# Four stage functions of an eight-stage network: the next turn's front is issued between the steps of this turn's back

**Profiler page.** How to read it: one execution, slowest core, us unless ns; L and a number is a source line. 1 busy time by engine, 2 the same in 40 slices (tenths; PEclk the granted TensorE clock), 3 DMA queues, 4 the chain that set the end, 5 groups by cost and what they waited for, 6 DMA issues and landing times. The chain is left out here.

```text
span 9837.8 us, 154520 instructions
## 1 busy us (share of the span) xinstructions
PE 8183.8 (83%) x54586; PEld 5781.8 (59%) x54586; DVE 6622.6 (67%) x13044; ACT 5750.0 (58%) x10023; POOL 1404.2 (14%) x1289
## 2 busy tenths in 40 slices
PE   6788887998887888788889996488887888779985
PEld 5666665776663444444566774366665666557664
DVE  7999997775447989899822224577755666557763
ACT  6777776776336777777634333255544555347763
POOL 0000000000220000000011111144421344110001
PEclk8888888999998998889989997699999999889997
DMA  0000000000001211111200000000000000000000
GB/s 29 0 0 0 0 0 4 0 0 9 0 0 42 78 73 70 70 70 70 97 18 0 0 0 2 6 0 0 0 4 7 0 0 0 4 7 0 0 3 17
DMA packets 54615, 167.14 MB, mean 17 GB/s; under 512 B 8074, under 2 KB 31200, under 8 KB 37728
## 3 DMA queue, kind: packets, MB, share of 16 engines
q1 hardware_dynamic: 54496, 165.56, 4.8%
HBM read 157.13 MB, written 8.42 MB: 17 GB/s over the span
## 5 line engine op out<-in xcount | busy, mean ns | idle before, releaser
L1920 ACT ACTIVATE l1a_bond<-l1a_bond,l1a_pos 128x512 f32<-128x512 f32 x1024 | 654.3, 712 | 263.6 <-DVE l1a_bond L1661 261.0
L820 ACT ACTIVATE l1f_hT<-l1f_pH,l1f_b 128x512 f32<-128x512 f32 x512 | 351.8, 687 | 522.1 <-PE l1f_pH L768 513.2
L1661 DVE TENSOR_TENSOR l1a_bond<-l1a_a_bond,l1a_b_bond_in 128x2048 f32<-128x2048 f32 x256 | 585.5, 2287 | 33.1 <-DVE l1a_prod L1617 18.0
L395 DVE TENSOR_TENSOR_SCAN l0a_state<-l0a_decay,l0a_drive 128x1024 f32<-128x1024 f32 x256 | 584.2, 2282 | 34.0 <-ACT l0a_decay L581 34.0
L1665 DVE TENSOR_TENSOR l1a_dmg<-l1a_a_dmg,l1a_b_dmg 128x2048 f32<-128x2048 f32 x256 | 584.7, 2284 | 0.0
L1739 PEld LDWEIGHTS l1a_p<-l1a_prod,ident 128*128 128x128 f32 x4096 | 486.6, 198 | 156.2 <-issue 79.2
L2366 POOL TENSOR_TENSOR l2t_inv<-l2t_n,minus_half 128x16 f32<-128x16 f32 x128 | 420.0, 3281 | 1025.4 <-DVE l2t_n L2271 1025.2
L494 PE MATMUL l0a_pY<-l0a_prod,ident 128*128 128x256 f32 x2048 | 564.6, 426 | 1.1 <-DVE l0a_prod L400 1.1
L1739 PE MATMUL l1a_p<-l1a_prod,ident 128*128 128x128 f32 x4096 | 505.8, 284 | 60.4 <-DVE l1a_prod L1617 51.4
L776 PEld LDWEIGHTS l1f_pY<-l1f_w,l1f_hT 128*128 128x128 f32 x4096 | 496.0, 200 | 75.4 <-issue 38.3
L575 ACT ACTIVATE l0a_dta<-l0a_dt,l0a_floor,l0a_a_neg 128x255 f32<-128x255 f32 x1024 | 528.6, 591 | 3.6 <-DVEq L352 3.6
(11 more groups left out here) (472 smaller groups left out, 19641.9 us busy)
## 6 DMA issues: line engine op xcount, KB each, us to landing
l1a_window<-val_rows SPq DMA_DIRECT2D x128, 1024.0 KB, 4.6
val_rows<-l1a_val SPq DMA_DIRECT2D x32, 128.0 KB, 1.9
out<-rows SPq DMA_DIRECT2D x1, 4096.0 KB, 15.9
l1f_w<-L_ffn_W SPq DMA_DIRECT2D x1, 2048.0 KB
l2t_wqkv<-L_ffn_wqkv SPq DMA_DIRECT2D x2, 768.0 KB, 4.4
l0a_w_conv<-L_attn_conv_w SPq DMA_DIRECT2D x1, 1024.0 KB, 5.1
l0a_pick<-bc_pick SPq DMA_DIRECT2D x1, 1024.0 KB, 6.9
l0f_w<-L_ffn_w SPq DMA_DIRECT2D x1, 1024.0 KB, 7.0
```

Source lines behind the costliest of these rows:

```text
L395: chain.link(eng.tensor_tensor_scan(out=state[k][:, :, :].rearrange("p g s -> p (g s)"), data0=decay[k][:, :, :].rearrange("p g s -> p (g ...
L1661: eng.tensor_tensor(bond[b % RING][:, :, :, :], windows_of(a_bond, b), b_bond_in[:, half, :, :].unsqueeze(1).to_broadcast([P, BATCH, SEQS, ...
L1920: ins = eng.activation(bond[b % RING][:, j, :, :], bond[b % RING][:, j, :, :], ACT.Gelu, bias=pos[:, k:k + 1])
```

**Old kernel.**

- time, median of 3: 9840.55 us
- profiled execution: time, span: 9839.38 us, 9837.8 us
- TensorE matmul (PE) busy: 8183.8 us (83%)
- VectorE (DVE) busy: 6622.6 us (67%)
- ScalarE (ACT) busy: 5750.0 us (58%)
- GpSimd (POOL) busy: 1404.2 us (14%)
- mean granted TensorE clock: 0.92 of full speed

**Task.**

```python
# l0f (its second half), l1f: experts, top 2 of 8, gates = softmax of the two
y = sum_e gate[e] * (gelu(x @ W1[e] + b1[e]) @ W2[e] + b2[e])   # hidden 256 (l0f, no biases) and 512 (l1f)
# l2a: linear attention, 16 heads of 8
q, k = l2norm(x @ Wq), l2norm(x @ Wk); v = (x @ Wv) * factor
y = (q @ (k.T @ v)) @ Wo                                       # k.T @ v within a head
# l2f: two layers, each a local attention (unchanged) and then, on token-shifted rows h
h = layernorm(h) * lg + lb; a, g = split(h @ w1 + b1); x = x + (a * gelu(g)) @ w2 + b2
# l3f: dense feed-forward
y = gelu(x @ w1 + b1) @ w2 + b2                                # hidden 512
```

**Change tried.** Each stage peels its first and last turns and gives the loop's turn both this turn's back and the next turn's front. In the experts the next turn's transposes and routing run beside experts 2 to 7; a second copy `xT_route` feeds the router, and gates are made in `gates_next` and copied. In the linear attention `y` moves from the bank of `pT` to that of `pM`. The gated feed-forward has three `pA` and three `gelu` buffers instead of two each, and its matmuls back to rows come one turn later. The last feed-forward has a `pY` of its own and issues one lane's back beside the other lane's hidden layer. The two `v` products of a lane, and likewise the two additions of `b2`, become one instruction. Cut to the queues that set the order:

```diff
 # experts, TensorE
+                def turn(i, more):
+                    eng.wait_ge(S.xT_ready, i + 1)
+                    hidden(i, 0)
+                    hidden(i, 1)
                     for e in range(E):
                         back_to_rows(i, e)
                         if e + 2 < E:
                             hidden(i, e + 2)
+                        if more and e == 2:
+                            S.front_transpose(eng, i + 1, 0, pX)
+                        elif more and e == 3:
+                            route_logits(i + 1)
+                        elif more and has_bias and e == 6:
+                            turn_gates(i + 1)
+                        elif more and has_bias and e == 7:
+                            biases(i + 1)
 # experts, ScalarE, after the Gelus of expert e
+                        if more and e == 4:
+                            rows_to_route(i + 1)
+                        if more and e == E - 1:
+                            rows_to_experts(i + 1)
+                            if has_bias:
+                                turned_gates(i + 1)
 # experts, VectorE, after adding expert e
+                        if more and e == 0:
+                            S.front_stats(eng, chain, i + 1, 0)
+                        elif more and e == 1:
+                            S.front_apply(eng, i + 1, 0)
+                        elif more and e == 4:
+                            route_first(i + 1)
+                        elif more and e == 5:
+                            route_second(i + 1)
 # linear attention, VectorE (kv, norm and residual of turn i unchanged)
+                def turn(i, more):
+                    normed(i)
+                    if more:
+                        rows_stats(i + 1)
...
+                    if more:
+                        rows_apply(i + 1)
...
+                    if more:
+                        squares_and_values(i + 1)
 # linear attention, TensorE, behind the matmul to oT, and behind that to y
+                    if more:
+                        rows(i + 1)
...
+                    if more:
+                        project(i + 1)
 # gated feed-forward, TensorE
+                def turn(i, before, two_before, more, two_more):
+                    eng.wait_ge(S.xT_ready, i + 1)
+                    if before is not None:
+                        eng.wait_ge(gelu_ready, before * GLU + GLU)
+                        eng.wait_ge(gated_ready, before * GLU + 1)
+                    hidden(i, 0)
+                    if before is not None:
+                        back(before, two_before)
+                    hidden(i, 1)
+                    if more:
+                        S.front_transpose(eng, i + 1, 0, pX)
+                    eng.wait_ge(gelu_ready, i * GLU + 1)
+                    hidden(i, 2)
+                    if two_more:
+                        shift(i + 2)
 # last feed-forward, TensorE
+                def turn(i, before, two_before, more):
+                    hidden(i, 0)
+                    if before is not None:
+                        back(before, two_before, 1)
+                    if more:
+                        eng.wait_ge(S.xT_ready, S.nth(i, 1))
+                        rows(i + 1)
+                    hidden(i, 1)
+                    back(i, before, 0)
 # last feed-forward, ScalarE, behind the Gelus of lane n
+                        if more:
+                            S.front_copy(eng, i + 1, n, pT[n][:, 0:SEQ])
```

More of the change, by code:

```diff
@@ L665, in _, with route_first @@
                 ins.then_inc(weights_ready, 1)
[L667 to L671, removed]
+                def route_first(i):
                     eng.wait_ge(logits_in_psum, i + 1)
@@ L723, in _ @@
                 eng.sem_inc(y_used, 2)
-                front(0)
+                S.front_stats(eng, chain, 0, 0)
+                S.front_apply(eng, 0, 0)
+                route_first(0)
+                route_second(0)
+                take_gates(0)
                 chain.restart()
                 with eng.Fori(0, S.turns - 1) as i:
-                    turn(i, lambda: front(i + 1))
-                turn(S.turns - 1, lambda: None)
+                    turn(i, True)
+                turn(S.turns - 1, False)
             @block.gpsimd
@@ L740, in turn @@
                                       below_top[:, :, :], ALU.pow).then_inc(expd_ready, 1)
-                    between()
+                ahead(0)
+                chain.restart()
+                with eng.Fori(0, S.turns - 1) as i:
+                    ahead(i + 1)
                     S.back_rstd_step(eng, chain, i, 0)
                     chain.restart()
[L745 to L749, removed]
+                S.back_rstd_step(eng, chain, S.turns - 1, 0)
             @block.tensor
@@ L792, in turn @@
                             hidden(i, e + 2)
[L793 to L806, removed]
+                        if more and e == 2:
[6 more added lines that the diff above has]
+                            biases(i + 1)
+                S.front_transpose(eng, 0, 0, pX)
+                route_logits(0)
+                if has_bias:
+                    turn_gates(0)
+                    biases(0)
+                with eng.Fori(0, S.turns - 1) as i:
+                    turn(i, True)
+                turn(S.turns - 1, False)
             @block.scalar
@@ L811, in _, with rows_to_route, rows_to_experts, turned_gates @@
                 eng.wait_ge(weights_ready, 1)
-                with eng.Fori(0, S.turns) as i:
-                    S.front_copy(eng, i, 0, pX[:, :])
+                def rows_to_route(i):
+                    eng.wait_ge(S.xt_in_psum, i + 1)
+                    eng.copy(xT_route[:, :], pX[:, :]).then_inc(route_xT_ready, 1)
+                def rows_to_experts(i):
+                    eng.copy(S.xT[0][:, :], pX[:, :]).then_inc(S.xT_ready, 1)
+                def turned_gates(i):
+                    eng.wait_ge(gT_in_psum, i + 1)
+                    eng.copy(gT[:, :], pL[0:E, :]).then_inc(gT_ready, 1)
+                def turn(i, more):
                     for e in range(E):
@@ L821, in _ @@
                                            bias=b1[:, k:k + 1] if has_bias else 0.0).then_inc(h_ready, 1)
-                            if has_bias and e == 2 and c == FC - 1:
-                                eng.wait_ge(gT_in_psum, i + 1)
-                                eng.copy(gT[:, :], pL[0:E, :]).then_inc(gT_ready, 1)
+                        if more and e == 4:
+                            rows_to_route(i + 1)
+                        if more and e == E - 1:
+                            rows_to_experts(i + 1)
+                            if has_bias:
+                                turned_gates(i + 1)
+                rows_to_route(0)
+                rows_to_experts(0)
+                if has_bias:
+                    turned_gates(0)
+                with eng.Fori(0, S.turns - 1) as i:
+                    turn(i, True)
+                turn(S.turns - 1, False)
         S.clear_semaphores()
@@ L2023, in _ @@
                         S.back_residual(eng, chain, i, n, y[n])
+                    if more:
+                        squares_and_values(i + 1)
                     chain.restart()
+                rows_stats(0)
+                rows_apply(0)
+                squares_and_values(0)
+                chain.restart()
+                with eng.Fori(0, S.turns - 1) as i:
+                    turn(i, True)
+                turn(S.turns - 1, False)
             @block.gpsimd
@@ L2028, in _, with rows, turn @@
                 chain = Chain(eng, S.p_chain)
-                with eng.Fori(0, S.turns) as i:
+                def rows(i):
                     for n in range(2):
                         S.front_rstd(eng, chain, i, n)
+                def turn(i, more):
+                    if more:
+                        rows(i + 1)
                     for n in range(2):
@@ L2034, in _ @@
                     chain.restart()
+                rows(0)
+                chain.restart()
+                with eng.Fori(0, S.turns - 1) as i:
+                    turn(i, True)
+                turn(S.turns - 1, False)
             @block.tensor
@@ L2038, in _, with rows, project @@
                 eng.wait_ge(weights_in, 64)
-                with eng.Fori(0, S.turns) as i:
+                def rows(i):
                     for n in range(2):
-                        S.front_transpose(eng, i, n, pT[n][:, 0:256])
+                        S.front_transpose(eng, i, n, pT[n][:, 0:SEQ])
+                def project(i):
                     for n in range(2):
@@ L2065, in _ @@
                         ins.then_inc(y_in_psum, 1)
+                    if more:
+                        project(i + 1)
+                rows(0)
+                project(0)
+                with eng.Fori(0, S.turns - 1) as i:
+                    turn(i, True)
+                turn(S.turns - 1, False)
             @block.scalar
@@ L2086, in _ @@
```

(183 more changed lines are left out.)

132 lines of the change are left out of this document (67 added, 65 removed).

**After the run.** The changed kernel takes 9347.67 us (median of 4, 9346.61 to 9350.38) against 9839.69 us for the kernel before in the same comparison: a ratio of 0.95, 95% interval 0.9484 to 0.9516, or 492 us less. The profiled execution's span is 9345.0 us at a mean granted TensorE clock of 0.93 (0.92 before).

The account below looks back on a forecast made before the run. Serial chains within a turn were taken as the bound, with expert stages nearer TensorE; stage gains of 80, 60, 90, 50, 25 and 95 us sum to 400, less 25, giving 9,465 us, range 9,410 to 9,560.

Parts of the forecast that it names:

- it charged more loads than before: Last feed-forward and both expert stages: two extra table loads a turn, 48 x 2 x 1.283 = 123 us if on the path.
- The 25 us taken off: All five places: 25 us subtracted from the summed gain for peeled turns and waits of queues with a fixed order.
- 400 us estimated for 15 turns of each stage: Sum of the stage gains: 80, 60, 90, 50, 25 and 95 us, as 15 of 16 turns can gain.
- Linear attention, estimated 17 us a turn: Linear attention: turn falls from 23 to 17 us by overlapping the next turn's front, gaining 90 us.
- the chain from keys and queries through the output to the next projection stays serial: Linear attention: this chain is not overlapped, so the turn is put at 17 us instead of 23.
- Last feed-forward, estimated 11 us a turn: Last feed-forward: turn falls from 17.4 to about 11 us, gaining 95 us.
- TensorE's 10.1 us: Last feed-forward: TensorE's busy time a turn at a clock of 0.79, set beside ScalarE's 9.0.
- ScalarE was put at 9.0 us: Last feed-forward: two more table loads of 1.283 us a turn raise ScalarE from 6.4 to 9.0 us.
- First experts, estimated 30.7 us a turn: First expert stage: turn falls from 36.0 to 30.7 us, gaining 15 x 5.3 = 80 us.
- The 28.0 us of the experts' cadence: First expert stage: one expert's tail follows the other by 3.50 us, 28.0 for eight.
- The 2.7 us added for transposes and router matmuls: First expert stage: transposes and router matmuls stay in TensorE's queue, bringing the turn to 30.7 us.
- estimated 75 and 60 us: Gated feed-forward: second pass 16.6 to about 13.3 us a turn, 50, first pass half, 25; second experts 64.1 to about 60, 60.

**Why the prediction was wrong: the cause was right, the gain of a turn was put too small.**

The forecast was 375 us faster; 492 were measured. The cause is the one forecast: the next turn's front runs beside this turn's back. It is shown in the linear attention, where putting the front behind the residual again, all else kept, took the turn from 13.8 to 22.2 us and the kernel from 9347.7 to 9471.9; and in the first expert stage, where moving only the routing back took the turn from 29.5 to 37.1 us and the kernel to 9470.5. These two stages gave 227 of the 494 us. In the second expert stage, the gated and the last feed-forward the overlap is read from the trace and was not undone.

*Fewer table loads are no cause by themselves.* They fell from 228 to 112, which at 1.283 us each would be 149 us on the path. One small activation ahead of each loop of the kernel before took them to 42 and left the time at 9834.6 us against 9842.3, a ratio of 0.9992 [0.9983, 1.0002]. The forecast had it the other way round: it charged more loads than before.

*The 25 us taken off* for peeled turns and waits had no row behind it, and came out near by luck: the stages give back 26.6 us before their first residual. So the miss lies in the turns: 400 us estimated for 15 turns of each stage, 520.8 measured.

*Linear attention, estimated 17 us a turn, measured 13.8 (42 us of the miss).* The failed step is how much leaves the serial chain. The forecast said that the chain from keys and queries through the output to the next projection stays serial, and took 6 us off the turn without saying which. The chain is still there, but the norm and residual of the result left it with the front, since the next projection needs rows of other tiles. The output `y` and the next projection in the kernel before, then in the changed kernel:

```profile
6136.52 1.72 PE L2064 MATMUL l2a_pT<-l2a_wo,l2a_oT 128*128 128x128 f32 x8
...
6146.49 5.27 PE L2045 MATMUL l2a_pQ<-l2a_wqkv,l2a_xT 128*128 128x384 f32 x8
```

```profile
5962.76 1.06 PE L2156 MATMUL l2a_pM<-l2a_wo,l2a_oT 128*128 128x128 f32 x8
5963.66 2.75 PE L2133 MATMUL l2a_pQ<-l2a_wqkv,l2a_xT 128*128 128x384 f32 x8
...
5966.44 0.60 ACT L2179 ACTIVATE l2a_sq<-l2a_pQ 128x512 f32<-128x512 f32 x1 [0.69 <-PE l2a_pQ L2133]
5966.69 0.73 DVE L132 TENSOR_SCALAR l2a_r<-l2a_pM,l2a_back_mv,l2a_back_rstd 128x128 f32<-128x128 f32 x2
5967.57 0.49 DVE L138 TENSOR_TENSOR rows<-rows,l2a_r 128x128 f32 x2 [0.15 <-DVE l2a_r L132]
5968.10 0.69 DVE L2058 TENSOR_REDUCE l2a_n<-l2a_sq 128x64 f32<-128x512 f32 x1
```

From the start of `y` to the start of the next projection it is 9.97 us before and 0.90 after (9.5 to 10.0 and 0.9 to 1.1 in all turns). With the front put back it is 9.5 to 9.9 again. These 9 us cover the whole fall of the turn, 8.8 us.

TensorE gets quicker as well: the eight projection matmuls took 5.27 us at a granted clock of 0.68 before and take 2.75 at 0.78. Little of that reaches the turn: from the projection's start to the next normalized queries and keys it is 8.1 us before and 7.3 after. Both lanes' squares are done at 5967.04, and VectorE takes them up at 5968.10, when it is through with the residual; VectorE is busy 180.99/16 = 11.3 of 13.7 us. The clock follows from the order: with the front put back it fell to 0.69 again. Matmuls that nobody reads, put into the gaps of the serial kernel, raised its mean to 0.93; the stretch from `y` to the projection stayed at 9.3 to 9.5 us, and the turn fell by 2.2 us, not by 8.8.

*Last feed-forward, estimated 11 us a turn, measured 8.28 (36 us of the miss).* Two terms were mis-sized. TensorE's 10.1 us was its busy time at a clock of 0.79; at 0.95 the same matmuls are 127.22/16 = 8.0 us. It was the largest term and set the estimate. And ScalarE was put at 9.0 us with four table loads a turn, where the trace has one. Beside 10.1 that could not show, but it is a floor of its own: with four loads put back by hand the kernel takes 9366.2 us and the turn 9.30, with ScalarE busy without a gap. So of the 2.7 us, 1.7 are TensorE's term and the margin on it, and the last 1.0 the loads; how the 1.7 divide was not tried.

*First experts, estimated 30.7 us a turn, measured 29.5 (17 us of the miss).* The 28.0 us of the experts' cadence held. The 2.7 us added for transposes and router matmuls, which stay in TensorE's queue, were too much: they push it back by 0.44 and 0.81 us in the changed kernel's timeline. What the estimate did not see is which move pays. VectorE's path from the last expert's sum through norm, residual and routing, with GpSimd's 5.43 us power in it, to the first expert's sum takes 14.8 us in the kernel before. With transposes and copies early but routing late it still takes 14.9, while the transposes and the router's matmuls now stand among the experts in TensorE's queue, and the stage is slower than before (37.1 against 35.7). From the start of the norm's statistics to that sum it is 13.6 us before; with the routing early as well it is 6.2:

```profile
2575.77 0.87 DVE L123 BATCH_NORM_STATS2 l0f_back_stats<-l0f_r 128x6 f32<-128x128 f32 x4
...
2582.00 1.13 DVE L711 SCALAR_TENSOR_TENSOR l0f_r<-l0f_pY,l0f_gates,l0f_r 128x128 f32<-128x128 f32 x4
```

*Gated feed-forward and second experts:* estimated 75 and 60 us, measured 73.6 and 62.3 for the whole stages. That is close partly because two errors cancel. Over the 15 turns they gained 89.0 and 70.7: the gated second pass came out as estimated (48.6 for 50), but the first pass, put at half of it, gained 40.4 for 25. Then the first residual of each pass comes later, and 15 us of the gated gain and 8 of the experts' go back.

In the loops that start in the Gelu table, copies and Gelus run with no load at all (42 loads left of 228). The Trainium skill says in "ScalarE: Activation LUTs", section "Table sets: the hidden batching unit", that copies come as filler in every set; the trace agrees. TensorE's granted clock in the linear attention was 0.68 before, 0.78 after, and 0.93 with matmuls in its gaps. The Trainium skill says in "TensorE: Matmul & The Clock Gate", Part 1, that the clock follows how busy the engine has recently been; the traces agree.

**What to carry to other kernels.**

When a serial chain is to be overlapped, size each engine's floor by its work at the clock it will have once the gaps are gone, not by its busy time in the slow stretch (10.1 against 8.0 us in the last feed-forward). Write down what the next turn really waits for: here the norm and residual left the chain with the front, 9 us in place of the 6 estimated. Before moving pieces of a front, find the path that holds the buffers: here moving transposes without the routing made a stage slower, and moving both shortened its turn by 17% (35.7 to 29.5 us). Count table loads in the trace before charging or crediting them, and ask whether they stand in idle time: taking 186 of them away gained nothing that shows while the turn was serial, three more a turn cost 1.0 us once it was overlapped.

**What the runs showed of the hardware that was not expected.**

The loops of these five stages, whose first activation is a copy, had two table loads a turn (192 of the kernel's 228), and one activation of a single column ahead of the loop, in the table that the loop ends with, took both away (42 left in the kernel). A switch costs 1.28 us here and no more: with four loads a turn, a load issued at 9252.84 is followed by its Gelu at 9254.13.
